# A vision transformer block with top-k attention: the scores of a step's first three tiles issued together, and the next group's embedding two slots later

## What was changed

On TensorE, the scores of tiles 1 and 2 are issued at slot 0 right behind those of tile 0, instead of at slot 1; the wait that they had (for the exponential of the tile before tile 0, whose PSUM bank they reuse) comes with them. The embedding of the next group, 24 matmuls, is spread over slots 2 to 8 instead of 0 to 7. On ScalarE, the copy of the finished embedding moves from slot 7 to slot 8, which lies in the same unit of tiles (7, 8).

```diff
-    EMBED = (4, 4, 3, 3, 3, 3, 2, 2)
+    EMBED = (0, 0, 5, 5, 3, 3, 3, 3, 2)
...
-                if t == 7 and s.runs(0):
+                if t == 8 and s.runs(0):
                     g = s.group(0)
                     act.wait_ge(embedded, g + 1)
...
-                    if q.valid and q.pair_starts:
-                        pe.wait_ge(exp_made, past(q.n - (1 if t == 1 else 2)))
+                    if q.valid and q.pair_starts and t != 1:
+                        pe.wait_ge(exp_made, past(q.n - 2))
                         if t == 0:
...
                         score(q)
                         if t:
                             score(s.tile(t + 1))
-
-
-                    if t < len(EMBED) and s.runs(0):
+                        else:
+                            pe.wait_ge(exp_made, past(q.n))
+                            score(s.tile(1))
+                            score(s.tile(2))
+
+
+                    if 2 <= t < len(EMBED) and s.runs(0):
                         g = s.group(0)
-                        if t == 0:
+                        if t == 2:
                             pe.wait_ge(x_loaded, 16 * G * SH * C * (g + 1))
                             pe.wait_ge(v_copied, past(g))
                             pe.wait_ge(xn2T_copied, past(g - 2))
```

## The program it belongs to

```python
tokens = einsum('bsd,hd->bsh', patches, W) + b            # embedding
h = concat([cls_tok, concat([token, tokens]) + pos])
Q, K, V = heads of layernorm(h) @ W{q,k,v}.T + b{q,k,v}   # 8 heads of 16
attn = einsum('bhle,bhse->bhls', Q, K) / 4
topv, top_idx = top_k(attn, 26)
attn_w = zeros_like(attn).at[top_idx].set(softmax(topv))
h = h + einsum('bhls,bhse->bhle', attn_w, V) @ Wo.T + bo
affinity = softmax(layernorm(h) @ gate_weight).transpose(0, 2, 1)
gating, index = top_k(affinity, 24)
x_e = gelu(x_in @ w1 + b1) @ w2 + b2                      # x_in: the tokens at index
out = h + zeros.at[index].add(gating * x_e)
```

## Where the time went without the edit

| | |
|---|---|
| time, median of 3 runs (lowest to highest) | 2421.53 us (2415.62 to 2426.02) |
| profiled execution: its own time, its span | 2429.64 us, 2427.9 us |
| busy: VectorE (DVE) | 2119.8 us, 87% |
| busy: TensorE matmul (PE), weight load (PEld) | 2006.6 us, 83%; 1643.6 us, 68% |
| busy: ScalarE (ACT), GpSimd (POOL) | 1566.7 us, 65%; 958.3 us, 39% |
| mean granted clock of TensorE | 0.852 of full speed |

### One profiled run, no edit

The page is one execution under the profiler, slowest core; times in us unless marked ns, Lnnn a source line. Parts: engine busy times, 40 slices in busy tenths (PEclk is TensorE's granted clock), DMA queues, the critical chain, the costliest instruction groups (busy, mean ns, idle before and its releaser), DMA issues. The chain is left out here.

```text
span 2427.9 us, 64166 instructions
## 1 busy us (share of the span) xinstructions
PE 2006.6 (83%) x13675; PEld 1643.6 (68%) x13675; DVE 2119.8 (87%) x10733; ACT 1566.7 (65%) x5484; POOL 958.3 (39%) x1731
## 2 busy tenths in 40 slices
PE   2576888888888889888888888898888888888888
PEld 2454676677767667766766777676677677667677
DVE  1699999998999999999999999998999989999930
ACT  1355776766767676676767666676766767676652
POOL 2132444433444443444444334344434434443441
PEclk9679889988998888898899888888988989898765
DMA  7643233444323434432244443224444313430000
GB/s 113 75 51 44 34 47 57 57 52 53 46 38 43 58 57 51 55 50 37 40 58 57 53 52 50 39 37 58 57 50 55 48 30 49 57 57 9 8 4 7
DMA packets 153187, 114.96 MB, mean 47 GB/s; under 512 B 13690, under 2 KB 148456, under 8 KB 152776
## 3 DMA queue, kind: packets, MB, share of 16 engines
q1 hardware_dynamic: 152776, 110.50, 34.1%
HBM read 90.98 MB, written 6.49 MB: 40 GB/s over the span
## 5 line engine op out<-in xcount | busy, mean ns | idle before, releaser
L645 DVE MATCH_REPLACE8 left<-top,left 128x198 f32<-128x198 f32 x2400 | 815.4, 346 | 2.8 <-issue 2.8
L582 POOL TENSOR_TENSOR prob<-left,ex 128x198 f32<-128x198 f32 x800 | 477.1, 609 | 773.1 <-DVE left L645 600.2
L632 DVE MAX8 top<-left 128x8 f32<-128x198 f32 x2400 | 739.9, 349 | 4.6 <-issue 2.8
L1264 PE MATMUL pT<-ident,prob 128*99 128x128 f32 x1600 | 375.6, 321 | 81.9 <-POOL prob L582 73.8
L963 ACT ACTIVATE nmax<-top 128x1 f32<-128x1 f32 x800 | 150.3, 200 | 435.4 <-DVE top L632 417.2
L970 ACT ACTIVATE ex<-pS,nmax 128x198 f32<-128x198 f32 x800 | 296.6, 423 | 177.9 <-DVE left L645 166.4
L632 DVE MAX8 top<-pS 128x8 f32<-128x198 f32 x800 | 251.8, 353 | 158.4 <-issue 122.5
L1264 PEld LDWEIGHTS pT<-ident,prob 128*99 128x99 f32 x1600 | 247.2, 189 | 201.2 <-issue 83.5
L1076 PE MATMUL pA<-tokWT,X 126*99 126x128 f32 (+1 forms) x1280 | 298.1, 370 | 33.9 <-ACT xn2T L941 30.2
L573 POOL TENSOR_SCALAR hotS<-tok_iota,slotv 96x198 f32<-96x198 f32 x256 | 264.6, 1034 | 117.4 <-issue 85.2
L1076 PEld LDWEIGHTS pA<-tokWT,X 126*99 126x99 f32 (+1 forms) x1280 | 271.3, 282 | 47.6 <-issue 44.8
(11 more groups left out here) (160 smaller groups left out, 3356.0 us busy)
## 6 DMA issues: line engine op xcount, KB each, us to landing
X<-in_x_dram SPq DMA_DIRECT2D x192, 150.1 KB
X<-in_x_dram SPq DMA_DIRECT2D x192, 149.3 KB
X<-in_x_dram SPq DMA_DIRECT2D x192, 148.5 KB
QM<-QT SPq DMA_DIRECT2D x256, 24.8 KB, 1.9
HR<-Hs SPq DMA_DIRECT2D x32, 198.0 KB
out_dram<-Y SPq DMA_DIRECT2D x32, 198.0 KB
PT<-in_L_tok_W_dram SPq DMA_DIRECT2D x1, 294.0 KB, 2.8
PT<-in_L_ffn_b_dram SPq DMA_DIRECT2D x6, 8.0 KB
```

The lines of the kernel that those rows point to most:

```text
L582: pool.tensor_tensor(prob[:, q.buf, :], left[:, q.buf, :], ex[:, q.buf, :], ALU.mult) \
L632: dve.max(top[:, q.buf, 8 * r:8 * r + 8], src).then_inc(top_found[r], 1)
L645: dve.match_replace(left[:, q.buf, :], what, src, TAKEN).then_inc(taken[r], 1)
L1264: ins = pe.transpose(pT[m.bank][0:LC, at:at + 128], prob[:, m.buf, LC * c:LC * c + LC], ident[:, :])
```

## Timing with the edit

New time over old: 0.9666, so faster.

| | before | after |
|---|---|---|
| time, median of 4 runs each (lowest to highest) | 2423.78 us (2415.62 to 2427.33) | 2341.26 us (2338.44 to 2346.05) |
| ratio, with its 95% interval | | 0.9666 (0.9636 to 0.9697) |
| span of the profiled execution | 2427.9 us | 2344.3 us |
| DVE busy | 2119.8 us, 87% | 2119.4 us, 90% |
| PE busy | 2006.6 us, 83% | 1951.9 us, 83% |

The account below looks back on a forecast made before the run. VectorE was taken to set the pace, pausing only at step starts. Removing at most 100 us of pause before tiles 1 and 2, less 20 us given back, gave 80 us: 2341 us, range 2322 to 2380 us.

Parts of the forecast that it names:

- The pause before tiles 1 and 2: VectorE's 2.90 us wait at a step's start for late scores; the change removes it, about 3.2 us a start.
- The prediction's ceiling of 100 us: Most the change could gain before tiles 1 and 2: 131.9 us at 31 later step starts less 32 us.
- The pause of some 2.6 us before tile 0: VectorE's wait at the end of a loop pass, put down to the loop's jump; 12 x 2.63 = 32 us, untouched.
- A fifth, 20 us, is given back for shorter leads: Estimated loss elsewhere from scores having less lead over VectorE: 20 us of the 100 us.
- The lead stays: Tiles 3 and 4: VectorE comes 2.9 us sooner, but six of eight embedding matmuls, some 3 us, leave the queue ahead.
- The way to the other side: Slower if denser slots 2 to 8 and delayed experts make VectorE wait over 3.6 us a step: about 2434 us, chance 0.03.
- The embedding moves to slots where TensorE waits for probabilities anyway: Claim that the embedding's moved work falls in slots where TensorE is already waiting; no size of its own.

## Review

### Why the prediction was right

The prediction was 2341 us (2322 to 2380), the time 2341.26 us. The main cause of the gain: at nearly every step start VectorE, which sets the pace, had stood idle before tiles 1 and 2, because TensorE's in-order queue reached their scores too late, behind the next group's embedding, a wait of that embedding and the experts; this idle time went, 89.2 us before and 1.4 us after. The table gives the idle time of VectorE before the maxima over fresh scores, in us, added up from the timelines of the five kernels:

| | before | whole change | scores moved alone | embedding moved alone | scores moved on to the end of slot 1 |
|---|---|---|---|---|---|
| first fill, tiles 0 to 2 | 32.2 | 29.3 | 29.1 | 30.4 | 28.6 |
| tile 0, at the top of a loop pass (11 times) | 30.0 | 29.8 | 29.4 | 30.5 | 30.5 |
| tiles 1 and 2 of later steps | 89.2 | 1.4 | 0.2 | 9.0 | 69.7 |
| later tiles | 7.0 | 15.4 | 4.1 | 0.9 | 1.5 |
| sum | 158.4 | 75.8 | 62.8 | 70.7 | 130.3 |
| span of that execution | 2427.9 | 2344.3 | 2336.3 | 2336.6 | 2396.7 |

The spans follow the sums: 82.6 us less idle time and 83.6 us less span with the change; 54.5 us more idle time and 52.4 us more span with the scores of tiles 1 and 2 at the end of slot 1. The kernel with the scores moved alone has the smallest sum but also 27.2 us of waiting for the gate's logits, where all others have 15.6 us. The two kernels with one part alone fit less closely: their sums are 95.6 us (84.0 us with those logits) and 87.7 us below that of before, their spans 91.6 and 91.3 us. The execution profiled for the whole change was the slowest of its four, so the medians, not these spans, compare the three.

Point by point:

- **The pause before tiles 1 and 2 is what the change removes: right.** 89.2 us of it was there at later steps, 1.4 us is left. The prediction's ceiling of 100 us was a little high: it came from the sum of all idle time before that line, which also holds 7.0 us before later tiles and 2.9 us at the first step.
- **The pause of some 2.6 us before tile 0 stays: right.** It was put at 12 x 2.63 = 32 us; it is 30.0 us before and 29.8 us after, 11 times. It follows the jump back: the loop has 12 passes and so 11 jumps back, the pause stands at the top of those 11 passes, 2.6 to 3.2 us each time in the five kernels, and neither at the top of the first pass nor in the steps that are written out. Which mechanism makes it is not shown, as no run changed the loop. The trace before gives a hint: in the 7 us before tile 0's maximum the DMA queues of instructions began 4 to 6 transfers at these 11 starts, 3 at the starts in the middle of a pass, and 1 at the top of the first pass. The Trainium skill, page "Advanced Engine Details and Errata", section "Control Flow Timing", gives about 51 ns for an unconditional branch and 108 ns for one with a comparison; the pause here is more than twenty times that, so by these figures the branch by itself can't be it.
- **A fifth, 20 us, is given back for shorter leads: mis-sized, about 8 us.** Idle time before later tiles rose from 7.0 to 15.4 us. This term was some 12 us too high, and so was the gain before tiles 1 and 2 (100 us against 87.8 us). The two errors cancel; that the time was met to within 1 us is luck, the mechanism is not.
- **"The lead stays" for tiles 3 and 4: too strong.** The idle time before them rose from 3.2 to 11.6 us, most of what later tiles lost. Six embedding matmuls did leave TensorE's queue ahead of these scores, but of eleven and not of eight, as the prediction counted: five are left. At one start at the top of a loop pass VectorE waits 0.71 us for tiles 3 and 4. There the granted clock was 0.50, the level of 1.2 GHz, from tile 0's scores to these: ten embedding instructions took 2.34 us, where the same ten took 2.04 us in the next step.
- **The way to the other side, new waits of over 3.6 us at later tiles: didn't come.** The largest is 2.0 us.
- **The embedding moves to slots where TensorE waits for probabilities anyway: not so, and without harm.** In slots 2 to 8 of the kernel before, TensorE waited only 1.0 us for probabilities in the 29 steps with a pause. What took the moved work up lies behind them: the wait before the transposes of the experts' output, in slot 9, fell from 43.5 to 3.5 us with the change, and also to 3.5 us with the embedding moved alone.
- **What the prediction didn't see: the two parts do the same thing twice.** With the scores moved alone the kernel took 2344.75 us, with the embedding moved alone 2341.16 us, with both 2341.26 us. The gains don't add up because both take the same embedding matmuls out from ahead of the same two scores, and one is enough.
- **What it didn't see either: a wait, and not only work, stood ahead of the scores.** At 18 of the 29 starts with a pause TensorE stood still before the embedding, 30.2 us in all, until ScalarE had copied an earlier result out of the PSUM tile that the embedding overwrites; VectorE's pause at these 18 starts is 58.2 us. Both parts of the change take this wait out from ahead of the scores too. One step in which no experts run has a pause of 2.04 us behind such a wait of 3.14 us. How the 89.2 us divide between the embedding's work, its wait and the experts is not shown: no run took away one of them alone.
- **Position counts without the embedding as well.** At the end of slot 1, with no embedding ahead of them but with the experts of two slots, the same scores cost 58 us.

TensorE's faster clock (0.878 after, 0.852 before) is not the cause. With the scores moved alone it was 0.894 and with the embedding moved alone 0.882, and those times are no shorter; with the scores at the end of slot 1 it was 0.883, at 2399.24 us. TensorE's idle time before the transposes of the experts' output didn't count either: 3.5 us with the change and 31.4 us with the scores moved alone, with nearly the same time for the kernel.

The Trainium skill, page "TensorE: Matmul & The Clock Gate", section "Step-by-step: what each phase is for", says that matmuls stay in program order and only weight loads are pulled ahead. The trace before agrees: at one start the exponential that frees the bank of tiles 1 and 2 had ended at 1050.43, and their scores still began only at 1054.89, behind 0.95 us of waiting, the embedding and the experts.

### What to carry to other kernels

For the engine that sets the pace, look at where its waits lie and not only at how much they sum to; if one wait recurs at the same place of each step, see what stands ahead of its producer in that producer's in-order queue, and count what those instructions wait for as well as what they take. Issue what the pacing engine needs next first, or take enough away ahead of it: once the producer is in time, a second remedy for the same wait brings nothing, so try the parts of such a change alone. The gain is bounded by the sum of that wait, and the check is that the span falls by as much as the wait did.

### What the runs showed of the hardware

- VectorE and TensorE both pause at the top of a pass of a large loop: VectorE 2.6 to 3.2 us before tile 0's maximum, TensorE 2.3 to 4.0 us before tile 0's scores in the starts shown. The pause comes 11 times in 12 passes; the first pass, which no jump back leads to, has none. For VectorE that is some 30 us in every one of the five kernels, now its largest remaining wait. Which mechanism makes it is open.
- The same TensorE instructions at a step's start took 9.54 us at a granted clock of 0.82 and 11.50 us at 0.63, after about as long an idle time (2.47 and 2.79 us). A lead of 1 or 2 us read from one start of one trace can therefore be off by as much at another or in the next kernel; this is one reason why the 2365 us expected for the scores moved alone, worked out from the slower stretch for every start, came out as 2344.75 us.
